# Gated delta rule on eight cores: decays as a running product on VectorE, blocks of the inverse placed by DMA, residual on VectorE

## The chip, the cores and the metric

One Trainium2 chip, all 8 cores. Each core runs the same program on its own share of the tokens. The metric is the device time in microseconds of the slowest core. Every tensor is float32. The engines are named as in the profile: PE is TensorE, DVE VectorE, ACT ScalarE, POOL GpSimd, SP the engine that issues every DMA of this kernel.

## What is computed

A layer of four sequences of 512 tokens with 256 features, in three parts:

```
xn = layernorm(x)
s  = gated_delta(xn)            # 16 key heads, 32 value heads, head size 128
g  = silu(mixture_of_8_experts_top2(xn) + shared_expert(xn))
x  = x + s * g
```

The recurrent part, for each value head, with S a 128x128 state that begins at zero:

```
mixed = silu(causal_conv4(xn @ W_qkv));  q, k, v = split(mixed)
q = l2norm(q) / sqrt(128);  k = l2norm(k);  beta = sigmoid(xn @ W_b)
g = -exp(A_log) * softplus(xn @ W_a + dt_bias)
for t:  S = S * exp(g_t)
        S = S + beta_t * outer(k_t, v_t - k_t @ S)
        o_t = q_t @ S
out = (rmsnorm(o) * norm_w * silu(xn @ W_z)) @ W_out
```

## The kernel before

Each core owns 256 output tokens (two of four chunks of 128) and recomputes the recurrence of the 512 tokens that end with them. The recurrence runs chunk by chunk. Within a chunk the tokens' mutual influence is a strictly triangular 128x128 matrix `bmat` (products of keys, times the decay between the two tokens, times beta), and the chunk's updates are (I + bmat)^-1 applied to the values less what the incoming state already holds. One "head" below is a key head: two value heads by four chunks, 8 such matrices (`U = 8`), and there are 16 heads.

For each head, in order:

- **Projection.** `project(h, j)` for k, q and two v (L409), the convolution on DVE (`taps`, L1336) after a first tap on ACT, silu on ACT, then transposes by PE (`k_by_token`, `v_by_token`).
- **Norm of the keys.** ACT squares k, PE sums over the features with a column of ones (`norms`, L424), DVE makes beta/|k|^2 (`k_beta`).
- **Decays.** POOL multiplies the log decays with a mask (`masked_decays`, L1630), PE sums them for each pair of tokens and adds a large negative number where the pair is in the future (`decays`, L480 and L482), ACT takes the exponential. POOL multiplies with beta (`decays_by_beta`), DVE multiplies with the key products of `k_products` (L454): that is `bmat` (`b_of_head`, L1370).
- **Inverse.** The 32x32 blocks on the diagonal are copied out of `bmat` by PE and ACT (`diagonal_blocks`, L488; `keep_blocks`, L993). POOL keeps their 8x8 blocks (`blocks8`, L1668), DVE packs these (`compact`, L1391), PE spreads their rows (`spread_rows`, L499), DVE inverts them by substitution (`substitute`, L1400 to L1416, a chain of small operations). Two merges (8 to 16, 16 to 32: `merge_w`, `merge_x` on PE, `take_merge` on ACT, `merge` on DVE) give inverted 32x32 blocks `xq` and their transposes `xqT`. Then 32 to 64 (`join_w`, `join_x`) and 64 to 128 (`halves_w` L572 and L573, `halves_x` L582 and L583), written straight into the two PSUM banks that PE has first filled with the diagonal and with zeros (`place_diagonal`, L539 to L543). ACT and DVE copy the two banks to `inv`.
- **Recurrence.** `state_weights` (L593) multiplies the inverse with decayed keys (`decayed_k` on POOL) to `wt`. For chunk i, `read_state` adds `inv * v` (L610) and `wt * state` (L622) in one PSUM tile, ACT copies it to `upd`, `add_to_state` (L641) and `new_state` on DVE (L1445) make the next state. `query_state` and `attend` give the outputs of the last two chunks.
- **Output.** Norm and gate on POOL, transposes, `project_out` (L688), a sum over heads on DVE.

The expert part (`hidden`, `down`) fills gaps at the beginning and the end. `load_scales` spreads the routing weights with 24 DMAs (L279).

Nothing schedules at run time. Every engine has one queue, and its order is written out as a list of steps, `for s in STEPS`, with `if live(s - 1): halves_w(s - 1)` and the like. In step s PE projects head s, inverts head s-1 and runs the recurrence of head s-1 (chunks 0 to 2) and s-2 (chunk 3). Waits are semaphores at the head of each function, and an engine that waits holds up all that is behind it in its own list.

## Time and profile before

| | |
|---|---|
| time, median of 3 runs | 901.82 us (869.29 to 932.6) |
| the profiled execution's own time | 878.18 us |
| its span on the slowest core (core 0) | 876.4 us |
| spans of the 8 cores | 862.5 to 876.4 us |
| mean granted TensorE clock, share of 2.4 GHz | 0.842 to 0.858 |
| PE busy | 817.3 us, 93% |
| DVE busy | 410.6 us, 47% |
| ACT busy | 279.3 us, 32% |
| POOL busy | 269.1 us, 31% |
| chain that ended last | PE 89%, DVE 5%, issue 3% |

The span is the time from the first to the last instruction of one core. Busy shares are means over the whole span. An fp32 matmul stands in the trace as two instructions, so that the counts of PE there are twice those in the code. The granted clock is what share of the full clock PE got in a stretch: 1.00 is 2.4 GHz, 0.50 is 1.2 GHz. Matmuls are pipelined: the start of the next row less the start of this one is what a row costs PE, and the duration printed beside it is some 0.17 us longer.

### The profile page before, as it was taken

The page shows a single profiled execution, that of the slowest core. Times are in us where ns is not written, and L with a number is a line of the kernel's source. Part 1 is how long each engine was busy: PE and PEld are TensorE (multiplying, and loading weights), DVE is VectorE, ACT ScalarE, POOL GpSimd, SP SyncE. Part 2 cuts the span into 40 slices and gives each one's busy share as a digit, 9 for nine tenths or more (in the row PEclk, how much of TensorE's full clock was granted, in tenths as well). Part 3 has the DMA queues.
Part 4 walks back from the last instruction along what each step waited for, and adds up shares of the span by engine and source line. Part 5 has one row for each costly group of instructions (what it writes and reads, how often), then busy time and mean ns, then how long its engine had stood idle before and what let it go on. Part 6 is the DMA issues. An engine that isn't in the chain of part 4 may idle for free.

```text
span 876.4 us, 23739 instructions; the slowest of 8 cores (862.5 to 876.4 us)
## 1 busy us (share of the span) xinstructions
PE 817.3 (93%) x9867; PEld 620.7 (71%) x9867; DVE 410.6 (47%) x930; ACT 279.3 (32%) x677; POOL 269.1 (31%) x357
## 2 busy tenths in 40 slices
PE   4997399989999999999998999999999999989997
PEld 3775277767767777767776777777777777857785
DVE  4546036372636546373637264553626263453411
ACT  3442025232332334232522234233512334232221
POOL 0232103333333332242333333332123333322301
PEclk9998569696989889696979788887858889796979
DMA  8124101010001000000001000000001000000000
GB/s 253 65 104 114 39 11 41 1 50 1 26 26 41 12 25 27 25 27 25 27 1 50 2 25 27 25 28 25 26 1 50 2 25 27 1 27 1 15 1 13
DMA packets 14661, 28.80 MB, mean 33 GB/s; under 512 B 1609, under 2 KB 7387, under 8 KB 14171
## 3 DMA queue, kind: packets, MB, share of 16 engines
q1 hardware_dynamic: 14555, 27.28, 10.1%
q8 instruction: 79, 1.29, 0.6%
q14 instruction: 27, 0.22, 0.1%
HBM read 27.00 MB, written 0.27 MB: 31 GB/s over the span
## 4 chain that ended last, share of the span: by engine, by line
PE 89%; DVE 5%; issue 3%; ACT 0%; POOL 0%; POOLq 0%; DVEq 0%; ACTq 0%
PE rps L409 15%; PE rps L573 4%; PE rps L572 4%; PE rps L583 4%; PE rps L582 4%; PE rps L610 4%; PE rps L369 4%; PE rps L454 4%; PE rps L593 3%; PE rps L641 3%; PE rps L480 3%; PE rps L515 3%; PE rps L507 3%; DVE x L1407 3%; PE rps L659 3%
## 5 line engine op out<-in xcount | busy, mean ns | idle before, releaser
L409 PE MATMUL rps<-xnT,w_in 128*128 128x512 f32 (+1 forms) x256 | 138.3, 673 | 0.0
L1336 DVE SCALAR_TENSOR_TENSOR conv<-rps,w_in,conv 128x509 f32<-128x509 f32 (+2 forms) x192 | 130.2, 678 | 6.2 <-ACT conv L956 1.7
L1727 POOL TENSOR_TENSOR gated<-o,z 128x512 f32<-128x512 f32 x16 | 21.9, 1369 | 243.4 <-DVE o L1459 243.4
L1668 POOL TENSOR_TENSOR bq<-bq,cst 128x256 f32<-128x256 f32 x16 | 11.6, 728 | 269.2 <-ACT bq L993 269.2
L1434 DVE COPY inv<-rps 128x512 f32<-128x512 f32 x16 | 11.1, 692 | 171.3 <-PE rps L583 171.3
L409 PEld LDWEIGHTS rps<-xnT,w_in 128*128 128x128 f32 x256 | 53.0, 229 | 35.6 <-issue 33.3
L1034 ACT ACTIVATE upd<-rps 128x256 f32<-128x256 f32 x64 | 24.6, 384 | 159.4 <-PE rps L622 82.8
L582 PEld LDWEIGHTS rps<-xq,wh 32*64 32x64 f32 x256 | 30.0, 164 | 27.3 <-issue 21.5
L1013 ACT ACTIVATE wh<-rps 64x512 f32<-64x512 f32 x16 | 9.5, 592 | 123.3 <-PE rps L573 123.3
L573 PE MATMUL rps<-xqT,bmat 32*64 32x32 f32 x256 | 47.3, 271 | 0.0
L610 PEld LDWEIGHTS rps<-v,inv 128*128 128x128 f32 x256 | 39.5, 208 | 10.7 <-issue 8.3
L572 PE MATMUL rps<-half,bmat 64*64 64x32 f32 x256 | 46.9, 270 | 0.1
L507 PEld LDWEIGHTS rps<-xqT,bqs 32*32 32x32 f32 x2048 | 21.3, 108 | 35.7 <-issue 35.7
L583 PE MATMUL rps<-half,wh 64*64 64x32 f32 x256 | 46.2, 267 | 0.0
L610 PE MATMUL rps<-v,inv 128*128 128x128 f32 x256 | 44.2, 299 | 1.8 <-DVE state L1449 1.0
L582 PE MATMUL rps<-xq,wh 32*64 32x32 f32 x256 | 45.6, 264 | 0.0
L1421 DVE TENSOR_TENSOR xq<-rps,xq 128x256 f32<-128x256 f32 x32 | 13.6, 425 | 66.4 <-PE rps L515 66.4
L1407 DVE TENSOR_TENSOR x<-x,t 128x48 f32<-128x48 f32 (+2 forms) x96 | 43.0, 448 | 3.3
L956 ACT ACTIVATE conv<-rps,w_in 128x512 f32<-128x512 f32 x64 | 40.3, 629 | 11.6 <-PE rps L409 11.6
L1640 POOL TENSOR_TENSOR decay_b<-decay,beta_k 128x512 f32<-128x512 f32 x32 | 33.3, 1063 | 30.1 <-DVE beta_k L1350 29.9
L507 PE MATMUL rps<-xqT,bqs 32*32 32x32 f32 x2048 | 24.6, 196 | 17.3 <-DVE xqT L1416 17.3
L1630 POOL TENSOR_TENSOR gm<-cst,g_all 128x512 f32<-128x512 f32 x32 | 33.1, 1039 | 21.1 <-DVE g_all L1288 13.8
(195 smaller groups left out, 1773.6 us busy)
## 6 DMA issues: line engine op xcount, KB each, us to landing
w_in<-in_w_in SPq DMA_DIRECT2D x16, 520.0 KB, 3.4
w_z<-in_w_z SPq DMA_DIRECT2D x16, 256.0 KB, 2.7
w_out<-in_w_out SPq DMA_DIRECT2D x16, 256.0 KB, 3.0
wd<-in_ffn_down SPq DMA_DIRECT2D x1, 2176.0 KB, 11.1
wg<-comb_rows SPq DMA_DIRECT2D x10, 128.0 KB, 8.9
wg<-in_ffn_gate SPq DMA_DIRECT2D x1, 1024.0 KB, 14.0
wu<-in_ffn_up SPq DMA_DIRECT2D x1, 1024.0 KB, 16.5
wg<-in_ffn_gate SPq DMA_DIRECT2D x1, 640.0 KB, 10.4
```

The lines of the kernel that those rows point to most:

```text
L369: done = nc.tensor.matmul(ps[HID_BANK[j % 2]][:, half_ * OUT_T:(half_ + 1) * OUT_T], w[:, j, k * P:(k + 1) * P], xnT[:, k, T0:T], start=(k ...
L409: done = nc.tensor.matmul(ps[PROJ_BANK[j]][:, 0:T - t0], w_in[h % 2][:, k * 4 * P + j * P:k * 4 * P + (j + 1) * P], xnT[:, k, t0:T], start ...
L454: done = nc.tensor.matmul(ps[K_BANK][:, cs], qkT[h % 2][:, 1, cs], qkT[h % 2][:, 1, cs], start=True, stop=True)
L507: done = nc.tensor.matmul(ps[TRI][rows, u * Q:(u + 1) * Q], bqs[rows, lv, u, :], xqT[h % 2][rows, u, :], start=True, stop=True)
L572: nc.tensor.matmul(ps[TRI][H:P, u * H:u * H + Q], bmat[h % 2][0:H, u, H:P], half[0:H, u, :], start=True, stop=True)
L573: done = nc.tensor.matmul(ps[TRI][H:P, u * H + Q:(u + 1) * H], bmat[h % 2][BLOCKS[1], u, H:P], xqT[h % 2][BLOCKS[1], u, :], start=True, st ...
L582: nc.tensor.matmul(to[0:H, at:at + Q], wh[BLOCKS[2], u, :], xq[h % 2][BLOCKS[2], u, :], start=True, stop=True)
L583: done = nc.tensor.matmul(to[0:H, at + Q:at + H], wh[H:P, u, :], half[H:P, u, :], start=True, stop=True)
L610: done = nc.tensor.matmul(ps[SCAN][:, g * P:(g + 1) * P], inv[h % 2][:, g * NC_ + i, :], v[h % 2][:, g * NC_ + i, :], start=(g == 0), stop ...
L956: nc.scalar.activation(conv[:, j, span(j)], src, ACT.Copy, scale=w_in[h % 2][:, TAPS + j * KC + KC - 1:TAPS + (j + 1) * KC]).then_inc(conv ...
L1336: nc.vector.scalar_tensor_tensor(dst, src, w_in[h % 2][:, k:k + 1], dst, ALU.mult, ALU.add).then_inc(tap_done, 1)
L1407: nc.vector.tensor_tensor(x8[:, :, k + 1:R], x8[:, :, k + 1:R], t8[:, :, k + 1:R], ALU.subtract).then_inc(x8_done, 1)
```

## The change

1. **Decays.** ACT takes exp(g) for each token at once. PE turns the table so that a row is one of the 128 units (head, value head, chunk); ACT copies it without its first token, which stays 0 (`take_rows`); SP stores it to HBM (`store_rows`) and, head by head, loads the head's 1,024 numbers into every partition (`load_rows`). DVE then makes the decay of every pair with one `tensor_tensor_scan`: along the tokens, state = state * step + start, where `starts` is the identity, so that row s begins with a 1 at token s and is 0 before it. The masked sums on POOL and PE and the exponential on ACT are gone.
2. **Norm of the keys.** From the transposed keys, squared on ACT with a running sum (four chunks), in place of one square and four PE products.
3. **Diagonal blocks.** Four DMAs inside SBUF copy the 32x32 blocks from `bmat` to `bq`, where PE and ACT did it.
4. **Inverse.** `inv` and `invT` are cleared once, by POOL. Six DMAs place the 32x32 diagonal blocks of each head (two into `invT`, four into `inv`). ACT places the joined 32x32 blocks. `halves_w` and `halves_x` are 8 products of 64x64 each, where each had 16 of 64x32. ACT copies the last quarter.
5. **Residual.** `wt`, `kg` and their work on PE, POOL and ACT are gone. For chunk i > 0 PE multiplies keys and state (`read_state`, one product of 256 columns), DVE forms v less gamma times that (`residual`, two operations), PE applies the inverse (`solve`).
6. **Order.** The lists of all five engines are written anew. The expert products keep their number.

The diff, cut to its core:

```diff
+            def store_rows():
+                sp.wait_ge(rows_out, 2)
+                sp.dma_start(g_rows.rearrange("(u t) -> u t", t=C), g_out[:, :]).then_inc(rows_stored, 16)
+            def load_rows(h):
+                if h == 0:
+                    sp.wait_ge(rows_stored, 16)
+                sp.wait_ge(decay_done, counts(h - 1)(1))
+                src = g_rows[h * U * C:(h + 1) * U * C].unsqueeze(0)
+                sp.dma_start(step_rows[h % 2][:, :], src.partition_broadcast(P)).then_inc(rows_in[h % 2], 16)
+            def diagonal_blocks(h):
+                ...
+                sp.wait_ge(b_done, c(2) + 2)
+                for rows in BLOCKS:
+                    sp.dma_start(bq[rows, :, :], bmat[h % 2][rows, :, rows]).then_inc(diag_in, 16)
+            def place(h):
+                ...
+                sp.wait_ge(xqT_done, c(XT) + XT)
+                for rows in BLOCKS[:2]:
+                    sp.dma_start(invT[rows, :, rows], xqT[h % 2][rows, :, :]).then_inc(half_in, 16)
+                for rows in BLOCKS[2:]:
+                    sp.dma_start(inv[h % 2][rows, :, rows], xq[h % 2][rows, :, :]).then_inc(half_in, 16)
+                for rows in BLOCKS[:2]:
+                    sp.dma_start(inv[h % 2][rows, :, rows], xq[h % 2][rows, :, :]).then_inc(inv_in, 16)
...
-            def decays(h, g):
-                nc.tensor.matmul(bank[:, :], cst[:, AFTER:AFTER + P], gm[h % 2][:, g * NC_:(g + 1) * NC_, :].rearrange("p u t -> p (u t)"),
-                                 start=True, stop=False)
-                nc.tensor.matmul(bank[:, C0 * C:NC_ * C].rearrange("p (u t) -> p u t", t=C), ident,
...
-            def place_diagonal(h):
...
             def halves_w(h):
-                pe.wait_ge(e_done, counts(h)(1) + 1)
+                pe.wait_ge(x32_done, c(3) + 3)
+                pe.wait_ge(half_in, c(64) + 64)
                 for u in range(U):
-                    nc.tensor.matmul(ps[TRI][H:P, u * H:u * H + Q], bmat[h % 2][0:H, u, H:P], half[0:H, u, :], start=True, stop=True)
-                    done = nc.tensor.matmul(ps[TRI][H:P, u * H + Q:(u + 1) * H], bmat[h % 2][BLOCKS[1], u, H:P], xqT[h % 2][BLOCKS[1], u, :],
+                    done = nc.tensor.matmul(ps[TRI][H:P, u * H:(u + 1) * H], bmat[h % 2][0:H, u, H:P], invT[0:H, u, :],
                                             start=True, stop=True)
...
-            def state_weights(h, g):
...
+            def read_state(h, i):
+                pe.wait_ge(st_done, c(5) + 2 * i - 1)
+                pe.wait_ge(upd_done, c(4) + i)
+                nc.tensor.matmul(ps[SCAN][:, 0:REP * P], qkT[h % 2][:, 1, i * C:(i + 1) * C], state[:, :], start=True, stop=True).then_inc(ks_ps, 1)
             def solve(h, i):
+                else:
+                    pe.wait_ge(r_done, c(6) + 2 * i)
                 for g in range(REP):
+                    rhs = resid[:, g * P:(g + 1) * P] if i else v[h % 2][:, g * NC_, :]
+                    done = nc.tensor.matmul(ps[SCAN][:, g * P:(g + 1) * P], inv[h % 2][:, g * NC_ + i, :], rhs, start=True, stop=True)
...
+            def decays(h):
+                dve.wait_ge(rows_in[h % 2], 16 * (h // 2 + 1))
+                dve.wait_ge(db_done, counts(h - 1)(2))
+                nc.vector.tensor_tensor_scan(decay[h % 2][:, :, :].rearrange("p u t -> p (u t)"), step_rows[h % 2][:, :], starts[:, :], 0.0,
+                                             ALU.mult, ALU.add).then_inc(decay_done, 1)
+            def residual(h, i):
+                dve.wait_ge(u_ps, c(4) + i)
+                dve.wait_ge(ks_ps, c(3) + i)
+                for g in range(REP):
+                    u = g * NC_ + i
+                    nc.vector.scalar_tensor_tensor(resid[:, g * P:(g + 1) * P], ps[SCAN][:, g * P:(g + 1) * P],
+                                                   col(h, NGAM, u), v[h % 2][:, u, :], ALU.mult, ALU.add).then_inc(r_done, 1)
```

The three places of the order that matter. First PE, from the first product of the 32-to-64 join to the key products of the next head. Before:

```order
L524 MATMUL rps<-xqT,bmat 32x32 x16
L539 MATMUL rps<-xq,cst 32x4x32 x4
L542 MATMUL rps<-xq,zeros 32x4x32 x2
L543 MATMUL rps<-zeros 64x4x64
...
L565 MATMUL rps<-xq,wq 32x32 x16
L424 MATMUL rps<-cst,conv 128x1 x2
L572 MATMUL rps<-half,bmat 64x32
L573 MATMUL rps<-xqT,bmat 64x32
...
L409 MATMUL rps<-xnT,w_in 128x512 x2
L582 MATMUL rps<-xq,wh 64x32
L583 MATMUL rps<-half,wh 64x32
...
L454 MATMUL rps<-qkT 128x128 x4
```

and now:

```order
L471 MATMUL rps<-xnT,w_in 128x512 x2
L561 MATMUL rps<-xqT,bmat 32x32 x16
L643 MATMUL rps<-upd,scores 128x128 x2
L482 MATMUL rps<-cst,conv 128x1 x2
L570 MATMUL rps<-wq,xq 32x32
L571 MATMUL rps<-xq,wq 32x32
L572 MATMUL rps<-xq,wq 32x32
...
L471 MATMUL rps<-xnT,w_in 128x512 x2
L580 MATMUL rps<-invT,bmat 64x64 x8
L514 MATMUL rps<-qkT 128x128 x4
L587 MATMUL rps<-inv,wh 64x64 x8
```

The placing of the diagonal is gone from PE, the halves are 8 and 8 products, and a projection or the key products stand ahead of, between and behind them.

Second DVE, from `b_of_head` of head s to the substitution. Before:

```order
L1370 TENSOR_TENSOR bmat<-rps,decay_b 128x512 x2
...
L1449 COPY state<-rps 128x256
L1386 TENSOR_TENSOR v<-rps,k_norm 128x512
L1391 TENSOR_REDUCE b<-bq 128x64
L1377 TENSOR_TENSOR scores<-rps,decay_b 128x512
L1386 TENSOR_TENSOR v<-rps,k_norm 128x512
L1445 SCALAR_TENSOR_TENSOR state<-state,prep,rps 128x128 x2
L1400 SCALAR_TENSOR_TENSOR x<-rps,neg_first,cst 128x8x7
```

and now:

```order
L1371 TENSOR_TENSOR bmat<-rps,decay_b 128x512 x2
...
L1452 COPY state<-rps 128x256
L1378 TENSOR_TENSOR scores<-rps,decay_b 128x512
L1436 SCALAR_TENSOR_TENSOR resid<-rps,prep,v 128x128 x2
L1393 TENSOR_REDUCE b<-bq 128x64
L1360 SCALAR_TENSOR_TENSOR decay<-step_rows,starts 128x1024
L1448 SCALAR_TENSOR_TENSOR state<-state,prep,rps 128x128 x2
L1471 TENSOR_TENSOR acc<-rps,acc 128x512
L1436 SCALAR_TENSOR_TENSOR resid<-rps,prep,v 128x128 x2
L1402 SCALAR_TENSOR_TENSOR x<-rps,neg_first,cst 128x8x7
```

The scan (L1360) of head s+1, the sum over heads (L1471) and two residuals (L1436) now stand between `b_of_head` and the substitution, with the packing (L1393), which needs the DMA of the diagonal blocks.

Third SP, one head in the middle of the kernel. Before three DMAs:

```order
L284 DMA w_in<-in_w_in 128x1040
L288 DMA w_z<-in_w_z 128x512
L292 DMA w_out<-in_w_out 128x512
```

and now fourteen:

```order
L317 DMA bq<-bmat 32x8x32 x4
L304 DMA w_z<-in_w_z 128x512
L308 DMA w_out<-in_w_out 128x512
L330 DMA invT<-xqT 32x8x32 x2
L332 DMA inv<-xq 32x8x32 x2
L334 DMA inv<-xq 32x8x32 x2
L300 DMA w_in<-in_w_in 128x1040
L295 DMA step_rows<-g_rows 128x1024
```

Each of the ten that move blocks has runs of 32 numbers, 128 bytes.

## Rows read from the trace of the kernel before

**Rows 1.** Part 1 of the page: busy time, share of the span, instructions.
```profile
PE 817.3 (93%) x9867; PEld 620.7 (71%) x9867; DVE 410.6 (47%) x930; ACT 279.3 (32%) x677; POOL 269.1 (31%) x357
```

**Rows 2.** Timeline, the rows of `spread_rows` (start, duration): first, second and last head.
```profile
69.83 1.02 PE L499 MATMUL rps<-b_rows,cst 128*128 128x448 f32 x2
...
134.98 0.92 PE L499 MATMUL rps<-b_rows,cst 128*128 128x448 f32 x2
...
810.90 0.92 PE L499 MATMUL rps<-b_rows,cst 128*128 128x448 f32 x2
```

**Rows 3.** Stretches, one head and its slow part: length, busy by engine, clock, DMA.
```profile
420.87:468.65 47.78, 47.78 (x607) 35.77 (x606) 24.44 (x51) 18.81 (x43) 16.02 (x20) 0.86 0.08 24
443.60:463.30 19.70, 19.70 (x115) 14.88 (x112) 6.53 (x11) 3.44 (x8) 5.41 (x7) 0.65 0.00 1
```

**Rows 4.** Stretches of PE work that the change removes or shortens.
```profile
419.58:420.87 1.29, 1.29 (x6) 0.77 (x5) 0.61 (x2) 0.00 (x0) 1.21 (x4) 1.00 0.00 0
438.13:438.94 0.81, 0.81 (x10) 0.81 (x9) 0.49 (x2) 0.50 (x3) 0.00 (x0) 1.00 0.00 0
461.98:463.31 1.33, 1.33 (x16) 0.80 (x15) 1.09 (x2) 1.01 (x4) 0.00 (x0) 1.00 0.00 0
439.98:443.59 3.61, 3.61 (x115) 2.35 (x108) 2.95 (x7) 2.33 (x8) 3.10 (x4) 1.00 0.02 5
444.12:448.02 3.90, 3.90 (x33) 3.18 (x32) 2.31 (x4) 0.00 (x0) 3.90 (x5) 0.90 0.02 4
```

**Rows 5.** Timeline of PE: a projection, then the small products of a merge.
```profile
479.99 1.88 PE L409 MATMUL rps<-xnT,w_in 128*128 128x512 f32 x4
481.80 0.75 PE L507 MATMUL rps<-xqT,bqs 32*32 32x32 f32 x64
```

**Rows 6.** Timeline of DVE within one head: start, duration, tile.
```profile
465.20 0.59 DVE L1391 TENSOR_REDUCE b<-bq 128x64 f32<-128x256 f32 x1
...
469.61 0.28 DVE L1400 SCALAR_TENSOR_TENSOR x<-rps,neg_first,cst 128x56 f32<-128x56 f32 x1
...
475.43 0.65 DVE L1468 TENSOR_TENSOR acc<-rps,acc 128x512 f32<-128x512 f32 x1
476.00 2.30 DVE L1336 SCALAR_TENSOR_TENSOR conv<-rps,w_in,conv 128x509 f32<-128x509 f32 x3
479.56 0.42 DVE L1421 TENSOR_TENSOR xq<-rps,xq 128x256 f32<-128x256 f32 x1 [1.26 <-PE rps L515]
...
480.39 0.57 DVE L1445 SCALAR_TENSOR_TENSOR state<-state,prep,rps 128x128 f32<-128x128 f32 x2
```

**Rows 7.** Tile wg: duration ns min/median/max of a DVE product, by size.
```profile
L1321 DVE TENSOR_TENSOR wu<-wu,wg x6: 681/950/956, 155.0 to 859.6; 128x768 f32<-128x768 f32 x5, 128x512 f32<-128x512 f32 x1
```

**Rows 8.** Page part 5: POOL's blocks8, mean ns of one, idle before it.
```profile
L1668 POOL TENSOR_TENSOR bq<-bq,cst 128x256 f32<-128x256 f32 x16 | 11.6, 728 | 269.2 <-ACT bq L993 269.2
```

**Rows 9.** Timeline of SP's queue: start and time to issue all 24.
```profile
68.92 13.38 SPq L279 DMA_DIRECT2D wg<-comb_rows  x24
```

**Rows 10.** DMA issues: count, KB each, median us from issue to landing.
```profile
wg<-comb_rows SPq DMA_DIRECT2D x10, 128.0 KB, 8.9
...
out<-acc SPq DMA_DIRECT2D x2, 128.0 KB, 1.8
...
wg<-comb_rows SPq DMA_DIRECT2D x2, 16.0 KB, 3.9
```

**Rows 11.** Line 1407, a step of the substitution: duration ns min/median/max.
```profile
L1407 DVE TENSOR_TENSOR x<-x,t x96: 174/304/952, 71.4 to 815.8; 128x48 f32<-128x48 f32 x16, 128x40 f32<-128x40 f32 x16, 128x32 f32<-128x32 f32 x16, 128x24 f32<-128x24 f32 x16
```

**Rows 12.** Stretches: PE idle and after it, a short idle, a third clock level.
```profile
86.90:101.80 14.90, 0.04 (x5) 0.01 (x1) 0.17 (x1) 2.17 (x5) 4.00 (x4) 0.56 0.28 59
101.80:124.00 22.20, 22.18 (x163) 15.04 (x163) 3.02 (x6) 2.29 (x4) 0.00 (x0) 0.50 0.01 1
470.00:475.00 5.00, 3.48 (x21) 2.82 (x19) 4.52 (x13) 1.01 (x3) 3.98 (x5) 1.00 0.11 9
620.00:635.00 15.00, 15.00 (x358) 11.03 (x358) 7.22 (x17) 8.04 (x24) 1.19 (x1) 0.81 0.13 38
```

More of the change, by code:

```diff
@@ L43 @@
 NL = len(LEVELS)
-BETA, GAM, WSUF, GAMC = range(4)
-KINDS = 4
+BETA, GAM, NGAM, WSUF, GAMC = range(5)
+KINDS = 5
 def constants():
@@ new lines, in _ @@
+                if s == -3:
+                    hidden(1)
+                if live(s) and s > 0:
+                    k_by_token(s)
+                if s == 1:
+                    merge_x(0, 1)
+                if s == -1:
+                    hidden(7)
+                if s == -2:
+                    decay_sums()
+                if s == 0:
+                    hidden(10)
+                if live(s - 2):
+                    solve(s - 2, 3)
+                if s == 17:
+                    down(0, 5)
@@ L789, in _ @@
+                if s == 1:
+                    solve(0, 1)
+                if s == -5:
+                    hidden(0)
+                if s == 17:
+                    down(1, 4)
+                if live(s - 2):
+                    project_out(s - 2)
+                if live(s - 1) and s > 1:
+                    read_state(s - 1, 2)
+                if s == -2:
+                    hidden(6)
+                if s == 1:
+                    add_to_state(0, 1)
                 if live(s) and s > 0:
-                    diagonal_blocks(s)
+                    spread_rows(s)
@@ new lines, in _ @@
+                if s == -5:
+                    statistics()
+                if live(s - 2):
+                    new_state(s - 2, 2)
+                    output(s - 2, 0)
+                if live(s) and s > 0:
+                    taps(s, 1)
+                if live(s - 1) and s > 1:
+                    merge(s - 1, 0)
+                if s == 1:
+                    merge(0, 0)
+                if live(s - 2):
+                    residual(s - 2, 3)
+                if s == -5:
+                    normalise()
@@ new lines, in _ @@
+                if live(s - 2) and s > 2:
+                    output(s - 2, 1)
+                if s == 2:
+                    output(0, 1)
+                if live(s):
+                    taps(s, 2)
+                if live(s - 1):
+                    scaled_v(s - 1, 1)
+                if s == 0:
+                    hidden_product(11)
+                if live(s):
+                    b_of_head(s, 0)
+                if s == 0:
+                    b_of_head(0, 1)
+                if live(s) and s > 0:
+                    b_of_head(s, 1)
+                    taps(s, 3)
@@ L1602, in _ @@
+                if live(s + 1) and s > -1:
+                    decays(s + 1)
             for i in range(NO):
```

1143 lines of the change are left out of this document (511 added, 632 removed).

## The prediction

> **What bounds the kernel now.** I read the busy shares first. PE is busy 93% of the span, no other engine half of it [rows 1], so the question is what PE's time is made of. Then the timeline, to see how the span divides. From the second head's `spread_rows` to the last one's there are 14 periods in 675.9 us, 48.3 us a head; ahead of the first lie 69.8 us, behind the last 65.5 us; the first period took 65.2 us [rows 2]. Then one head in the table of stretches: in 47.8 us PE has no gap at all, DVE is busy 24.4 us, ACT 18.8, POOL 16.0 [rows 3]. PE alone sets the period. Last the clock: in 19.7 us of that head the granted clock was 0.65, over the whole head 0.86 [rows 3]. At 1.00 throughout the same work would take 0.35 x 19.7 = 6.9 us less, 40.9 us. The slow part begins within the halves (their row still shows 0.90) and lasts through the projection and the second halves: many products of 32 columns, and PE never idle.
>
> **PE's work after the change.** By head, with prices near the full clock [rows 4]: two pairs of decay products, 2 x 1.29 = 2.6 us; the four sums of key squares, 0.8; the second `state_weights` with the diagonal blocks, 1.33, and the first `state_weights` again 0.77, together 2.1; placing the diagonal and joining, 3.61, of which I keep 0.6 for the 24 small products that stay (a merge's 32 take 0.75 with their tail [rows 5]), so 3.0; the first halves, 3.90 for 16 products, and the second alike, of which half remain, so 3.9. `read_state` exchanges two products of 128 columns for one of 256 and is left at nothing. Sum 12.4 us; 40.9 - 12.4 = 28.5 us of PE work a head at full clock. The 64x64 products are priced like the 64x32 ones (0.24 us each), as the time of these does not look like that of 32 columns; if the price went by columns, 3.9 us would come back.
>
> **DVE's work.** 24.4 us now [rows 3], less `half` 0.42 and the copy of half of `inv`, about 0.7; plus three residuals at the price of the state update of the same shape, 0.57 each [rows 6], 1.7 us; plus the scan of 1,024 elements. No row shows a scan. A plain product takes 681 ns for 512 elements and 956 for 768, that is 1.07 ns an element, hence 1.22 us for 1,024 [rows 7]: nothing suggests less. Each element needs the product and the sum of the one before it, so I take two turns an element, 2.4 us, which is my upper bound too. DVE comes to 27.4 us, just under PE. The Trainium skill ("DVE: opcode table, instruction layouts, handler registers and perf-mode slots", section 6, on feedback) says that the built-in scan runs at half throughput. By that rule the higher value stands; no row here shows a scan. With one turn an element the period below would be 1.2 us and the whole 18 us shorter.
>
> POOL loses `gm` and `kg` (four operations of about 1 us a head) and ACT the exponentials and the copies of `wt` and `inv` against the key squares and the small blocks; both stay below 20 us a head and cost nothing while they are not waited for.
>
> **The chain that replaces PE.** With 28.5 us of PE and 27.4 of DVE, the order decides. I follow one head from the end of one substitution to the end of the next, since it comes back to the same DVE queue:
>
> - Two merges. DVE does a state update 0.57, an output 0.42 (the size of the merge's sum), the key taps 2.3, merge and transpose 0.83 (479.56 to 480.39), residual 0.57 [rows 6]: 4.7. Then PE does the second merge, 0.7 [rows 5], ACT its copy, and `solve` comes between: 6.6 us until the second `merge_x` ends. The query taps lie beside this.
> - PE alone: two projections at 1.8, `join_w` 0.4, `join_x` 0.6 [rows 5], query norm 0.4 (half of 0.81), `attend` 0.5 and key products 1.0 (4 and 8 instructions where six of `state_weights` took 0.77), `halves_w` 1.95 (half of 3.90) [rows 4]: 8.45 us. `halves_w` comes 5.5 us into this. The fourth DMA of `place` is issued 2.6 us into it (0.9 for DVE's merge, three issues of 0.56), so a landing of up to 2.9 us is covered and each microsecond more is a wait; 0.1 with the value below.
> - `b_of_head` 1.3 us, then four DMAs in SBUF, `blocks8` 0.73 [rows 8], packing 0.59 [rows 6], 0.2 for hand-overs. SP takes 13.38 / 24 = 0.56 us for each issue of this kind [rows 9], so the last begins 1.7 us after the first. From issue to landing 16 KB of small pieces out of HBM took 3.9 us, 128 KB out of SBUF in long rows 1.8, 128 KB of small pieces 8.9 when 24 such transfers piled up [rows 10]. I take 3.0, between the first two, as source and target are SBUF and nothing piles up: 4.7 us in all, bounds 3.5 and 10.6. Leg 7.5 us.
> - Behind the packing on DVE: scan 2.4, state 0.6, sum over heads 0.65, residual 0.6: 4.25 us [rows 6]. Here the queue order costs, since `spread_rows` is ready sooner.
> - Substitution: 469.61 to 475.43, 5.8 us [rows 6]. One of its operations takes between 0.17 and 0.95 us for like sizes [rows 11], the long ones where POOL works beside DVE. With fewer POOL products beside it I take 5.3.
>
> Sum 6.6 + 8.55 + 7.5 + 4.25 + 5.3 = 32.2 us; with 1.3 us for falls of the clock around the halves, **33.5 us a head** against 48.3. PE then idles some 5 us a head in gaps of up to 2 us; 1.5 us of idling stood in a stretch where the clock stayed at 1.00 [rows 12].
>
> SP now issues 14 DMAs a head, 14 x 0.56 = 7.8 us of 33.5, not a bound. `load_scales` (13.4 us) stands between the diagonal blocks of head 1 and `place(1)`, which is wanted some 23 us later: covered. `load_rows(h + 3)` waits for a scan that ends before the next diagonal blocks are ready, so it delays none. The path that makes the rows (exponential, transpose, store, load) runs under the 17 expert products of the beginning.
>
> **The sum.** Beginning: 69.8 less four pairs of decay products, 5.2, and 0.8: 64 us. 15 periods of 33.5: 502.5. The first period before was 16.9 us longer than the others, with PE idle 14.9 us inside one function from 4.6 us after the last of the 24 DMAs of `load_scales` was issued, and cold after it [rows 2, 9, 12]; they are still there, so I keep 16.9. End: 65.5 less the 12.4 of PE work, plus three more hand-overs through residual and `solve`, some 1.2 us each, less what does not overlap: 54. Sum 637 us of span; the profiled execution lay 1.8 us over its span: 639. The median of the three runs before was 2.7% above the profiled one and the fastest 1% below it; I say **645 us**.
>
> **Rivals.**
>
> 1. *Landing is slow, clock holds.* Ten DMAs of 256 pieces of 128 bytes a head, where the kernel had none of that kind. Against: they come by fours and sixes, not by 24. At 8.9 us the chain grows by 5.9 in the diagonal leg and by 5.9 where `halves_w` waits for `place`: 45.3 us a head, 64 + 679.5 + 16.9 + 54 = 814, with the 1.8 us around the span **816 us**; a landing of 6 us gives 39.5 a head and 729. If instead the 64x64 products went by columns, `halves_w` would take 1.95 more: 35.5 a head, 669.
> 2. *A third clock level.* In 15 us of this trace the granted clock was 0.81 with PE busy throughout [rows 12]. If the dense new order kept it there, 28.5 us of PE work would be 35.2, and a period, with the PE parts of the chain (12 us) 2.8 longer and a little more waiting, about 36.5: 64 + 547.5 + 16.9 + 55 + 1.8, **685 us**. Against: the head above has 1.00 outside its slow part. The Trainium skill ("TensorE: Matmul & The Clock Gate", Part 1, on the peak-current limiter) says that an all-core kernel with dense matmuls should be budgeted at 1.95 GHz, which is this level.
> 3. *Slower than before.* The waits for DMAs, now at two places of every head on PE's own path (`halves_w`, and `spread_rows` behind the packing), become gaps of about 6 us, and PE gets 1.2 GHz after each: after the long gap 22.2 us of busy PE ran at 0.50 [rows 12]. With 8.9 us landing (45.3 us a head) the break-even is (876.4 - 64 - 16.9 - 54) / 15 = 49.4 us, so 4.1 us of PE's work done cold is enough; with half of it cold, 14.3 us, a head takes 59.6 and the kernel 64 + 894 + 16.9 + 54 + 1.8 = **1,031 us**. For: the clock fell before without any gap. Against: the fall came within long runs of 32-column products, most of which are gone, and denser products now stand between the rest.
>
> **How the numbers follow.** Forecast (period 30 to 37, 585 to 700 us): 0.62. Rival 1: 0.14. Rival 2: 0.09. Rival 3: 0.09. Below 585, which needs a period under 30 where PE's 28.5 stops: 0.03; the rest, between rival 1 and no change: 0.03. The range 590 to 750 holds the forecast but for its lowest part, rival 2 and some of rival 1. 2% is about what a measurement can tell here; faster by more than that takes all but rival 3 and a little of the rest: 0.88, the same 0.03, slower 0.09.
>
> **What would show it.** Right: rows of `spread_rows` 33 to 34 us apart; PE near 480 us busy at a mean clock above 0.93; the decay products gone; DVE above 75% busy; POOL's `blocks8` released by the DMA of `bq` about 4.7 us after the second `bmat`; the scan near 2.4 us; `halves_w` waiting for nothing. Wrong: `halves_w` or `blocks8` held by DMAs of 8 us and more, a granted clock of 0.50 in most of every head, 64x64 products near 0.5 us, or the 15 us stall at other heads too.

## The result and the profile after

The changed kernel takes 617.14 us (median of 4 runs, 607.34 to 621.69) against 889.28 us before (4 runs); ratio 0.7002, 95% interval 0.6769 to 0.7235. A second comparison gave 612.5 us against 874.16, ratio 0.6997 (0.6968 to 0.7026). Some executions of either kernel ran some per cent longer at a lower granted clock, and the ratios leave these out. Forecast: 645 us, range 590 to 750; 612.5 is 5% under it.

The page shows the slowest core of a profiled execution of 619.04 us, core 2. Its clock was lower than the others', so what follows reads core 0, whose span is 602.0 us. Span and busy times on the page, the counterpart of [rows 1]:

```profile
span 617.3 us, 20037 instructions; the slowest of 8 cores (597.7 to 617.3 us)
PE 537.8 (87%) x7916; PEld 403.4 (65%) x7916; DVE 413.2 (67%) x1011; ACT 259.5 (42%) x746; POOL 242.1 (39%) x296
```

Span and mean granted clock by core, two of the eight:

```profile
core 0: 602.0 us, clock 0.979
...
core 2: 617.3 us, clock 0.954
```

PE lost 280 us of busy time, DVE stayed where it was (two copies and slow small operations went, scans and residuals came). On core 0 the first `spread_rows` is at 63.3 us, the last at 548.1, the tail 54 us [rows 2]. Between lie a period of 30.7, one of 48.7, and thirteen of 31.2 on average. Twelve of these in the table of stretches (busy time with instructions, then granted clock, DMA share, GB/s):

```profile
core 0: us, PE busy (x) PEld busy (x) DVE busy (x) ACT busy (x) POOL busy (x), PEclk, DMA share, GB/s
174.45:548.07 373.62, 350.29 (x5761) 260.00 (x5760) 290.34 (x689) 179.52 (x528) 180.76 (x218) 1.00 0.24 59
```

Divided by 12: a period of 31.1 us, PE 29.2 of it, DVE 24.2, ACT and POOL 15 each. The clock is 1.00 in the mean, where it was 0.86 over a head before [rows 3]. PE idles 1.9 us a period; by the waits of PE from 174.4 to 548.1 us (waiting group and releaser: us in total, times, longest):

```profile
PE rps L633 <- ACT upd L1011: 10.3, 24, 0.6
PE rps L595 <- DVE state L1448: 4.6, 3, 2.2
PE rps L552 <- issue: 4.4, 5, 1.1
```

The largest lies inside the recurrence over the chunks: PE solves, ScalarE copies the solution (`upd`), and PE waits for the copy before it adds to the state. "Issue" is a stop that no semaphore ended; more on these in 3. The end of one head, on DVE, POOL and PE (start, duration, group, what ended an idle time):

```profile
391.57 0.73 POOL L1655 TENSOR_TENSOR bq<-bq,cst 128x256 f32<-128x256 f32 x1 [1.15 <-DMA bq<-bmat]
392.33 0.61 DVE L1393 TENSOR_REDUCE b<-bq 128x64 f32<-128x256 f32 x1 [0.45 <-POOL bq L1655]
392.86 2.28 DVE L1360 TENSOR_TENSOR_SCAN decay<-step_rows,starts 128x1024 f32<-128x1024 f32 x1
393.08 2.81 POOL L1662 TENSOR_TENSOR b_rows<-b,cst 128x448 f32<-128x448 f32 x1 [0.79 <-DVE b L1393]
393.81 1.89 PE L681 MATMUL rps<-w_out,gatedT 128*128 128x256 f32 x8
395.05 0.58 DVE L1448 SCALAR_TENSOR_TENSOR state<-state,prep,rps 128x128 f32<-128x128 f32 x2
395.69 0.70 PE L595 MATMUL rps<-state,qkT 128*128 128x256 f32 x2
396.22 0.92 PE L536 MATMUL rps<-b_rows,cst 128*128 128x448 f32 x2
```

What to see: the scan holds DVE until 395.1, so the state's update comes late, its end releasing `read_state` at 395.69, and POOL's `b_rows`, 0.96 us in the kernel before, takes 2.81 beside the scan. Yet PE does not stop: the 1.89 us of `project_out` cover just this. In this head the chain and PE's own work end together.

### The profile page after: what moved, and what is told of

It is laid out like the page before. It is cut to its first block, busy times and chain, and to the rows that moved or that the text cites. A ratio compares the mean times of both kernels' runs of the same rounds, so it can differ in the third digit from the quotient of the medians.

```text
span 617.3 us, 20037 instructions; the slowest of 8 cores (597.7 to 617.3 us)
## 1 busy us (share of the span) xinstructions
PE 537.8 (87%) x7916; PEld 403.4 (65%) x7916; DVE 413.2 (67%) x1011; ACT 259.5 (42%) x746; POOL 242.1 (39%) x296
## 4 chain that ended last, share of the span: by engine, by line
PE 70%; issue 8%; DMA 7%; DVE 5%; ACT 5%; SPq 3%; POOL 2%; ACTq 0%; DVEq 0%; POOLq 0%
PE rps L471 14%; PE rps L615 6%; PE rps L595 5%; PE rps L652 5%; PE rps L633 4%; PE rps L681 4%; PE rps L552 4%; PE rps L544 4%; DMA inv<-xq 3%; PE rps L580 3%; PE rps L514 3%; PE rps L587 3%; PE rps L643 2%; PE rps L624 2%; PE rps L536 2%
## 5 line engine op out<-in xcount | busy, mean ns | idle before, releaser
L1634 POOL TENSOR_TENSOR decay_b<-decay,beta_k 128x512 f32<-128x512 f32 x32 | 35.4, 1109 | 201.6 <-DVE beta_k L1342 201.6
L471 PEld LDWEIGHTS rps<-xnT,w_in 128*128 128x128 f32 x256 | 46.2, 200 | 33.0 <-issue 30.6
L1662 POOL TENSOR_TENSOR b_rows<-b,cst 128x448 f32<-128x448 f32 x16 | 41.2, 2576 | 13.6 <-DVE b L1393 13.6
L633 PE MATMUL rps<-upd,kw 128*128 128x128 f32 x192 | 32.1, 291 | 15.2 <-ACT upd L1011 15.2
L633 PEld LDWEIGHTS rps<-upd,kw 128*128 128x128 f32 x192 | 26.7, 193 | 28.1 <-issue 28.0
L1011 ACT ACTIVATE upd<-rps 128x256 f32<-128x256 f32 x64 | 24.7, 386 | 38.5 <-PE rps L615 38.5
L552 PE MATMUL rps<-xq,wq 32*32 32x32 f32 x2048 | 26.4, 195 | 14.7 <-issue 14.1
L1360 DVE TENSOR_TENSOR_SCAN decay<-step_rows,starts 128x1024 f32<-128x1024 f32 x16 | 36.8, 2300 | 3.0 <-DMA step_rows<-g_rows 3.0
L595 PE MATMUL rps<-state,qkT 128*128 128x256 f32 x96 | 34.1, 438 | 4.9 <-DVE state L1452 2.9
L552 PEld LDWEIGHTS rps<-xq,wq 32*32 32x32 f32 x2048 | 21.8, 106 | 22.9 <-issue 20.4
L1644 POOL TENSOR_TENSOR kw<-k_tok,wsuf_b 128x512 f32<-128x512 f32 x32 | 35.6, 1115 | 0.0
L652 PE MATMUL rps<-w_z,xnT 128*128 128x256 f32 x128 | 35.4, 400 | 0.0
L1436 DVE SCALAR_TENSOR_TENSOR resid<-rps,prep,v 128x128 f32<-128x128 f32 x96 | 28.7, 339 | 9.5 <-PE rps L595 8.6
```

What stands on the lines that cost most here:

```text
L471: done = nc.tensor.matmul(ps[PROJ_BANK[j]][:, 0:T - t0], w_in[h % 2][:, k * 4 * P + j * P:k * 4 * P + (j + 1) * P], xnT[:, k, t0:T], start ...
L552: done = nc.tensor.matmul(ps[TRI][rows, (U + u) * Q:(U + u + 1) * Q], wq[rows, u, :], xq[h % 2][rows, u, :], start=True, stop=True)
L595: nc.tensor.matmul(ps[SCAN][:, 0:REP * P], qkT[h % 2][:, 1, i * C:(i + 1) * C], state[:, :], start=True, stop=True).then_inc(ks_ps, 1)
L633: done = nc.tensor.matmul(ps[SCAN][:, (REP + g) * P:(REP + g + 1) * P], kw[h % 2][:, g * NC_ + i, :], upd[:, g * P:(g + 1) * P], start=Tru ...
L652: done = nc.tensor.matmul(ps[Z_BANK][:, i * D:(i + 1) * D], xnT[:, k, T0 + i * C:T0 + (i + 1) * C], w_z[h % 2][:, k, :], start=(k == 0), s ...
L1360: nc.vector.tensor_tensor_scan(decay[h % 2][:, :, :].rearrange("p u t -> p (u t)"), step_rows[h % 2][:, :], starts[:, :], 0.0, ALU.mult, A ...
```

## The experiments

Theory 1 was: *PE's work is the bound* (29.2 of 31.1 us), and most of the gain came from 64-column halves, by their count and by the clock. The rival was the prediction's own sum, *the chain through DVE, SP's DMAs and POOL*. All runs are on all eight cores; ratios are to the kernel before, with their 95% interval; the changed kernel's is 0.6997.

**1. `b_wide`: only the halves, in the kernel before.**

```
-  matmul(ps[TRI][H:P, u*H:u*H+Q],     bmat[0:H, u, H:P], half[0:H, u, :])
-  matmul(ps[TRI][H:P, u*H+Q:(u+1)*H], bmat[BLOCKS[1], u, H:P], xqT[BLOCKS[1], u, :])
+  matmul(ps[TRI][H:P, u*H:(u+1)*H],   bmat[0:H, u, H:P], cst[0:H, IDENT:IDENT+H])
   (halves_x in the same way, right side cst[H:P, IDENT+H:IDENT+P])
```

> The kernel before with one thing changed: its 32 products of 64x32 in the two halves are 16 of 64x64 whose right side is a piece of the constants (so the inverse's upper right quarter is not the wanted one; the work has the size it has in the changed kernel). Theory 1 (the long runs of 32-column products bring the clock down): the clock holds near 1.00, 3.9 us of count and 6.9 us of clock go, the period is about 37.5 us and the time near 735 us. Rival A (only the count matters, the clock falls all the same): period 44, time about 830 us. Rival B (price by columns, clock unchanged): no difference, 889 us.

Measured: 714.59 us, ratio 0.8168 (0.8131 to 0.8204). The twelve periods from the fourth on are 37.6 us in the mean. This one edit is worth 161 us, six tenths of the whole change. The kernel before, in the table of stretches, from the end of the first halves (the last of [rows 4]) over a projection, the second halves (which end at 457.28) and the key products to the second `state_weights`:

```profile
448.02:461.98 13.96, 13.96 (x63) 10.39 (x63) 3.04 (x5) 2.44 (x5) 1.07 (x2) 0.54 0.00 0
```

A stretch of `b_wide` that begins a little earlier, with the end of the join, and has both halves in it:

```profile
373.60:388.00 14.40, 14.40 (x157) 11.37 (x148) 9.39 (x16) 5.67 (x12) 8.93 (x11) 1.00 0.12 38
```

Before, these 14 us ran at 0.54 with PE never idle; with 64 columns PE is as busy and the clock stays 1.00. Three rows of its timeline, the first halves, the projection behind them, and the second `state_weights`:

```profile
374.99 1.14 PE L572 MATMUL rps<-cst,bmat 64*64 64x64 f32 x16
376.06 1.98 PE L409 MATMUL rps<-xnT,w_in 128*128 128x512 f32 x4
...
382.04 0.83 PE L591 MATMUL rps<-inv,kg 128*128 128x128 f32 x6
```

1.14 us for the eight products of one `halves_w` (two instructions each), against 3.90 for sixteen. From the start of the first halves to the second `state_weights` it is 382.04 - 374.99 = 7.05 us here and 461.98 - 444.12 = 17.86 before. The difference, 10.8 us, is all that a period lost (48.3 to 37.6). About 5.1 of it is count: while the clock was still 1.00, a product of the first halves began every 0.228 us, 3.65 for sixteen, against 1.07 for eight now, and that twice. The other 5.7 are the clock: the second halves took 5.55 us at half clock, and what lies between and behind them took up to twice its time. The edit changes the number of products, their columns and the alternation of 64-row and 32-row weights at once; which of these brought the clock down it does not say. Its result is not the layer's, as the right sides are constants.

**2. `a_narrow`: the change with the halves cut again to 32 columns.**

```
   for u in range(U):
-      matmul(ps[TRI][H:P, u*H:(u+1)*H], bmat[0:H, u, H:P], invT[0:H, u, :])
+      for n in range(0, H, Q):
+          matmul(ps[TRI][H:P, u*H+n:u*H+n+Q], bmat[0:H, u, H:P], invT[0:H, u, n:n+Q])
   (halves_x in the same way)
```

> The changed kernel with each 64x64 product of the two halves split into two of 32 columns: 32 products a head more than 16, the same result. By the prediction's price (a product costs the same at 32 and 64 columns, 0.24 us): 3.9 us a head more on TensorE, period 35.1, time about 677 us. If the price goes by columns: no change, 617 us. If on top of the count the granted clock falls again as in the kernel before (0.65 in 20 us of each head): 7 us a head more still, about 780 us.

Measured: 652.21 us, ratio 0.7448 (0.7408 to 0.7488): by the ratios 39 us more than the changed kernel. Neither price was right. Timeline of PE, core 0:

```profile
409.04 3.51 PE L471 MATMUL rps<-xnT,w_in 128*128 128x512 f32 x4
412.48 2.17 PE L581 MATMUL rps<-invT,bmat 64*64 64x32 f32 x32
```

Stretches of the same head:

```profile
409.00:411.50 2.50, 2.50 (x8) 0.97 (x4) 2.15 (x4) 1.71 (x7) 2.50 (x3) 0.57 0.56 70
418.00:423.00 5.00, 4.25 (x19) 3.53 (x18) 2.52 (x5) 1.98 (x4) 2.79 (x4) 0.66 0.40 79
```

Sixteen products of 32 columns take 2.17 us, eight of 64 take 1.14: the time goes by count (0.14 us each), 2.0 us a head. That is not the 0.24 us of the kernel before, whose halves alternated between weights of 64 and of 32 rows. And the clock falls again in some heads, though not where the halves alone are: here a projection of 1.98 us takes 3.51 just ahead of them. Over the twelve periods the clock is 0.92 to 0.98 on the eight cores (0.97 on core 0, period 33.0 us), far from the 0.86 of the kernel before. Of the 39 us, 2 to 16 by the core lie in the first two periods (38.5 and 56.9 us for 30.7 and 48.7 on core 0). So 32 columns with even weights bring back only a small part of the old clock; what else was needed for the fall to 0.54 stays open.

**3. `a_spread`: the 24 transfers of routing weights spread.**

```
-  if s == 5: load_scales()
+  if 5 <= s < 11: load_scales(part s - 5)      # four of the 24 each
   (the six routed_hidden move from s = 2..8 to s = 9..13)
```

> The changed kernel with the 24 transfers that copy the routing weights issued four per head over six heads instead of one behind the other, and the six products that use them seven heads later. Theory 1 (TensorE's two stops of 3.8 and 10.3 us inside the merges of the second period come from the traffic of the 24 transfers): that period falls from 48.7 us to about 32, the span of an undisturbed core from 602 to about 585, the time to about 600 us. Rival (the stops belong to that place of the program and not to the transfers): the period stays 48.7 us and the time 617 us. A third possibility: the stop is only cut in six, each group of four stopping TensorE for 2 to 3 us, and the sum stays.

Measured: 605.59 us, ratio 0.6915 (0.6878 to 0.6952), 1.2% under the changed kernel's, 7 us. The second period falls from 48.7 to 33.2 us on core 0. Timeline of the changed kernel, SP's queue and PE:

```profile
88.17 13.53 SPq L284 DMA_DIRECT2D wg<-comb_rows  x24
...
108.11 1.07 PE L544 MATMUL rps<-xqT,bqs 32*32 32x32 f32 x61 [3.75 <-issue]
122.36 0.32 PE L552 MATMUL rps<-xq,wq 32*32 32x32 f32 x6 [10.29 <-issue]
```

PE stops twice inside a function, released by no semaphore, between 3 and 21 us after the last of the transfers was issued. With them spread, PE's stops of this kind fall from 22.9 to 11.4 us on core 0, in nine pieces of up to 2.0. On five of the eight cores one longer stop comes back instead, 3.6 to 5.8 us long and 5 to 9 us behind the last group of four transfers. So theory 1 holds for the place, the third possibility for the rest: about half of the stopping time remains.

What is late is PE's own instruction stream, as the DMA packets in the traces show. Instructions come by queues of their own; of one of them the page of the changed kernel says (packets, MB, share):

```profile
q8 instruction: 64, 1.05, 0.7%
```

That is 64 packets of 16 KB for 16,404 instructions of PE, its sequencer's included, 256 a packet (258 in the kernel before and in `b_wide`). On core 0 none of them starts between 81.3 and 105.9 us, where the 24 transfers are moved; the one of 105.94 lands at 106.92, PE goes on at 108.11, runs 254 products and weight loads, and stops again at 112.07; the next is moved from 120.04 to 121.00, and PE goes on at 122.36. In all traces kept, all 130 such stops of over 2 us between the first and the last `spread_rows` end 1.2 to 1.7 us after one of these packets landed, and so do 477 of the 478 stops of 0.6 to 2 us (within 1.1 to 1.7). Why the packets come late behind the transfers, by a queue or by the engines that they share, the traces do not say.

**4. `a_scan` and `a_scan_b`: the scan out of the chain.** In the first the scan of the next head stands ahead of the second `merge`, in the other ahead of `b_of_head`.

```
-  if live(s + 1) and s > -1: decays(s + 1)      # behind compact(s)
+  if live(s) and s > 0: decays(s)               # a_scan:   ahead of merge(s - 1, 1)
+  if live(s + 1) and s > 0: decays(s + 1)       # a_scan_b: ahead of b_of_head(s, 0)
```

> The changed kernel with one thing moved: the scan of the next head stands on VectorE ahead of the second merge, where VectorE is idle for 2.2 us, instead of behind the packing of the 8x8 blocks. Theory 1 (TensorE's own work, 29.1 us busy of a 31.2 us period, is the bound, the chain through VectorE hardly): the period stays between 30.7 and 31.2 us, time 609 to 617 us; GpSimd's b_rows falls from 2.6 us to 1.0 all the same, since the scan no longer runs beside it. Rival (the chain through the scan sets the period, as the sum of the prediction had it): 2.3 us leave the chain, the period falls to TensorE's 29.1 us, time about 588 us.

> The changed kernel with the scan of the next head in another hole of VectorE: the 1.5 to 2.2 us in which it waits for the key products, ahead of bmat, so that no merge is held up (in the first place tried, ahead of the second merge, TensorE waited 0.4 us a head for the merge and 0.6 us for the DMAs of the halves behind it). Theory 1 (TensorE's 29.2 us of work and its waits of 1.9 us set the period; the scan behind the packing costs nothing that TensorE sees): no more than 0.2 us a head, 604 to 617 us, same as the changed kernel within 1%. Rival (the moved scan of the earlier run gained 2.3 us at one end and lost it at the merge): here only the gain is left, a period of about 30.0, time 15 us under the changed kernel.

Measured: 619.52 us, 0.7073 (0.7035 to 0.7111), and 614.17 us, 0.7018 (0.699 to 0.7046): no gain from either, and the first is 1% slower. `b_rows` went back to 0.96 us. Groups (busy us, mean ns, idle before) of the changed kernel:

```profile
L1662 POOL TENSOR_TENSOR b_rows<-b,cst 128x448 f32<-128x448 f32 x16 | 41.2, 2578 | 11.8 <-DVE b L1393 11.8
```

and of `a_scan_b`:

```profile
L1663 POOL TENSOR_TENSOR b_rows<-b,cst 128x448 f32<-128x448 f32 x16 | 15.3, 959 | 11.7 <-DVE b L1393 11.7
```

So 1.6 us of POOL left the chain. Of DVE's 2.3 us only a part did: in the means over twelve periods of core 0, `bmat` begins 0.8 us later behind the moved scan, the packing ends 0.7 later, and `b_rows` ends 1.0 us sooner, both counted from the last `spread_rows`. Twelve periods of `a_scan_b`:

```profile
175.72:549.66 373.94, 348.05 (x5762) 259.81 (x5761) 292.61 (x689) 179.29 (x528) 168.09 (x217) 1.00 0.25 60
```

31.2 us each. The time is the one that theory 1 expected, but the run decides less than it was meant to. PE got a wait that it did not have before, in the waits of these periods:

```profile
PE rps L671 <- POOL gated L1723: 5.5, 11, 1.0
```

In `a_scan` likewise `b_rows` was done 1.0 us sooner, and PE's waits for the merge (4.2 us) and for `inv` (7.4) came instead. So 1.0 us less in this chain gained nothing, while other waits of 0.4 to 0.9 us a head came in; that the chain is no bound by itself is not shown by these two.

**5. `a_scan2`: the scan twice.**

```
+  if h > 0: tensor_tensor_scan(decay[h % 2], step_rows[h % 2], starts, 0.0, mult, add)
   tensor_tensor_scan(decay[h % 2], step_rows[h % 2], starts, 0.0, mult, add)
```

> The changed kernel with the scan done twice from the second head on (2.3 us more on VectorE, in the same place behind the packing, GpSimd locked out beside it as beside the first). Theory 1 (VectorE has slack where the scan stands): moving the scan away gave nothing, so a part of the second one is absorbed too; 0.5 to 1.2 us a head, time 625 to 635 us. Rival (the chain through the scan is as long as TensorE's work, so that moving it away gave nothing only because TensorE stood behind it): 2.3 us a head, 34 us, time about 652 us.

Measured: 676.81 us, 0.7664 (0.761 to 0.7719), by the ratios 58 us over the changed kernel: more than either theory said. PE's largest waits over 12 periods:

```profile
PE rps L595 <- DVE state L1452: 33.1, 11, 3.7
PE rps L633 <- ACT upd L1011: 10.3, 24, 0.6
```

and these periods in the table of stretches:

```profile
187.18:606.96 419.78, 365.66 (x5762) 268.75 (x5760) 321.90 (x699) 179.27 (x528) 200.77 (x217) 0.96 0.20 52
```

The period is 35.0 us. `read_state` now waits 3.0 us a time for the state's update queued behind two scans, and with PE's gaps the clock falls to 0.96, so that the same work takes 30.5 us for 29.2. So the slack that theory 1 expected here does not exist: whatever the chain is longer shows in full, and more. Chain and PE are balanced at this point, as the eight rows above show.

**6. `a_pe2`: 1.98 us more for PE.**

```
+  for _ in range(2 if j == 3 and h > 0 else 1):     # in project(h, j)
```

> The changed kernel with one projection of each head (the last, four instructions, 1.98 us) done twice on TensorE, into the same bank, from the second head on. Theory 1 (TensorE's work is the bound): all of it shows, 15 x 1.98 = 30 us, time about 647 us. Rival (a chain through other engines is the bound, and TensorE's 2 us of idling a head absorb it): under 10 us.

Measured: 629.04 us, 0.7192 (0.7166 to 0.7219), by the ratios 17 us more than the changed kernel. Twelve periods:

```profile
179.83:568.56 388.73, 368.64 (x5809) 268.08 (x5808) 290.01 (x689) 179.30 (x528) 180.55 (x218) 1.00 0.25 57
```

The second pass adds 1.5 us of busy PE a head (30.7), not 1.98, and the period grows by 1.3 to 32.4. So 1.3 of 1.5 us show, as theory 1 said; the expected 1.98 had counted a row's duration, tail included, as if it were time.

**7. `a_diagpe`: the diagonal blocks through PE and ScalarE again.**

```
-  sp.dma_start(bq[rows, :, :], bmat[h % 2][rows, :, rows])     # four
+  matmul(ps[K_BANK][rows, 0:U*Q], identity block, bmat[h % 2][rows, :, rows])   # PE, behind solve(s - 1, 0)
+  activation(bq, ps[K_BANK][:, 0:U*Q], Copy)                   # ACT, behind take_updates(s - 1, 0)
```

> The changed kernel with one part undone: the four diagonal blocks go through TensorE (four products against the identity, about 0.4 us) and a copy on ScalarE (0.6 us), as in the kernel before, instead of through four DMAs. They are there about 1.2 us sooner. Theory 1 (TensorE's work is the bound): the period grows by the 0.4 us or less, as some of it falls into a wait of 0.65 us: time 615 to 624 us. Rival (the diagonal leg of the prediction's chain, 4.7 us of DMA, binds): the period falls by 1 us, time about 602 us.

Measured: 596.15 us, 0.6809 (0.6776 to 0.6842): 2.7% faster than the changed kernel, on the rival's side and past it. PE's products as a group:

```profile
L521 PE MATMUL rps<-bmat,cst 32*32 32x256 f32 x128 | 10.1, 386 | 0.0
```

PE's waits in 12 periods:

```profile
PE rps L576 <- DMA inv<-xq: 3.3, 7, 0.7
PE rps L629 <- ACT upd L1016: 2.8, 12, 0.5
PE rps L548 <- issue: 2.7, 3, 1.1
```

and the 12 periods, 30.6 us each:

```profile
172.97:539.76 366.79, 352.49 (x5857) 261.26 (x5856) 288.23 (x689) 183.52 (x540) 180.41 (x221) 1.00 0.20 56
```

The products fell into the hole of 0.65 us behind the solve: the wait for `upd` fell from 10.3 to 2.8 us, and PE's idling from 1.9 to 1.2 us a period, while its work grew by 0.2. The rival's reason, a shorter chain, does not account for this by itself: `b_rows` is done 0.9 us sooner here, hardly other than in `a_scan_b`, where the period stayed. Its share can be no more than PE's waits for the state behind the scan, 0.2 us a head in the mean of the eight cores, which are gone here; the wait for `upd` gave 0.6 and the stops 0.2. More is in the second period, 44.2 us instead of 48.7: PE's stops without a releaser, over the whole span, lie between 19.4 and 25.4 us on the eight cores of the changed kernel and between 11.7 and 18.2 here, with 64 DMAs fewer. That fewer small DMAs are the cause fits run 3; it was not separated from the rest of this edit.

**8. Combinations.** `a_fill_spread` has the spread of 3 and other PE work in the holes (`project_z`, `v_by_token`, half of `project_out`); `a_dpe_spread` is 3 with 7; `a_best` adds `a_scan_b`.

> The changed kernel with the 24 transfers spread over six heads, and four pieces of TensorE's work put where it waits 0.65 us for ScalarE's copy of an update: the first half of z behind the first solve, the values' transposes behind the first read of the state, and the output projection cut in two around the second update. Theory 1: a part of the 0.85 us a head that TensorE waits there goes, 0.5 x 15 = 7 us, on top of the 12 us of the spreading: time 597 to 600 us. Rival (the waits only move, to the residual and the state copies): 605 us.

> The changed kernel with both edits that gained: the 24 transfers spread over six heads, and the diagonal blocks through TensorE and ScalarE again. If the two gains (12 and 20 us) are separate things: about 32 us under the changed kernel, 585 us. If some of the second one was the second period's stop, which fell there from 48.7 to 44.2 us: about 27 us under it, 590 us.

> The last kernel with the scan ahead of bmat as well. Theory 1 (TensorE's work with the diagonal products is 29.4 us of a period of 30.6): at most 0.3 us a head more, 580 to 588 us, the same as the last kernel within 1%. Rival as above: 8 to 15 us faster than the last.

> The changed kernel unchanged, beside the next three on one chip, as their measure: 607 to 617 us.

Measured: `a_fill_spread` 608.38 us, 0.6921 (0.6869 to 0.6972), no better than 3 alone, as its rival said: PE's wait for `upd` is gone, 0.9 us a head in the mean of the eight cores, and waits for the state (1.0) and for the residual (0.3) stand in its place; `a_dpe_spread` 595.11 us, 0.6793 (0.6769 to 0.6817), short of both its sums; `a_best` 601.6 us, 0.6863 (0.683 to 0.6895), 1% worse; the changed kernel beside them 612.5 us, as expected. The two gains do not add: on cores 0 and 1 of `a_dpe_spread` the second period is down to 32 us, but one period, the seventh, takes 38.4, with a stop of the same kind in its timeline:

```profile
268.31 0.75 PE L541 MATMUL rps<-xqT,bqs 32*32 32x32 f32 x38 [6.93 <-issue]
```

The packet of instructions that ends it is moved from 266.16 to 267.12, some 12 us after the last group of transfers was issued. Seven of the eight cores have such a stop, of 2.4 to 9.7 us; on core 3, without it, the span is 568.7 us. Of all versions run, `a_dpe_spread` and `a_diagpe` are the fastest, 3% under the changed kernel; they can't be told apart.

## Why the prediction came out as it did

The forecast was nearer the truth in its total than in its reasons. Of the 33 us between 645 and 612.5 the period makes all, 15 times 33.5 less 31.2; that it came so near is in part luck, since the parts of its chain missed in both directions, and PE's idling is 1.9 us and not 5.

- **Beginning and end** (64 and 54 us): 63.3 and 54. Right.
- **The extra of 16.9 us**: 48.7 - 31.2 = 17.5, right in size on this core; on the eight cores the second period is 46.7 to 57.1 us. It comes in the second period and no longer in the first, since the transfers now stand behind the diagonal blocks of head 1 in SP's queue: issued from 88.17 us on, 25 us after the first `spread_rows`, where they began 0.9 us before it [rows 2, 9].
- **DVE's scan**, 2.4 us by the slower of two bounds: 2.28 in the timeline, 2.30 in the mean. The half-throughput rule of the Trainium skill ("DVE: opcode table, instruction layouts, handler registers and perf-mode slots", section 6) agrees with it.
- **DVE's work, 27.4 us a head**: 24.2. The new parts cost what was said; what stayed became cheaper. Group of the kernel before:

```profile
L1407 DVE TENSOR_TENSOR x<-x,t 128x48 f32<-128x48 f32 (+2 forms) x96 | 43.0, 448 | 3.3
```

and of the changed one:

```profile
L1409 DVE TENSOR_TENSOR x<-x,t 128x48 f32<-128x48 f32 (+2 forms) x96 | 18.2, 189 | 3.3
```

  That is 1.55 us a head, the long durations of [rows 11] gone with POOL's products beside them, where the text gave only 0.5 for the whole substitution; `beta_k` gave another 0.83 (994 to 167 ns).
- **PE's work, 28.5 us**: 29.2. Here two terms missed in opposite ways. The halves were said to save 3.9 us by keeping the price of 0.24 a product; run 1 has them save 5.1 at full clock, since the price itself fell from 0.23 to 0.13 from start to start. The rest of the change was said to save 8.5 us; `b_wide` has 36.6 us of PE a period at 0.97, some 35.4 at full clock, so that only 6.2 remain. The removed groups were priced about right. Counted from start to start, times the granted clock, in the mean of the eight cores, they give back 8.1 us a head from `b_wide` to the changed kernel: the decay products 2.5 (2.6 said), `state_weights` and the diagonal blocks 2.0 (2.1), the sums of squares 0.9 (0.8), placing and joining 2.8 (3.0). What was missed is that groups that stay cost some 1.9 us more: `read_state` and `solve` 0.6, "left at nothing", `q_products` 0.4, the projections 0.3, the values' transposes 0.2. A part of this is the tail ahead of PE's new waits, which this count takes in.
- **The clock, 6.9 us a head**: right for the changed kernel, whose twelve periods at 1.00 have all of it. Run 1 shows it in the kernel before (10.8 us a head less, of which 5.1 are count). The reason given, many products of 32 columns, is not borne out alone: in run 2 they bring the clock down to 0.92 to 0.98 only.
- **The chain, 32.2 us and 33.5 with clock**: core 0 between 365.83 and 397.18 has substitution 4.0 (5.3 predicted), merges 7.9 (6.6; 1.1 of it a stop without releaser), PE alone 8.2 (8.55), `b_of_head` to packing 6.9 (7.5), scan to residual 4.3 (4.25): 31.3. The landing of `bq` was mis-sized, 1.9 us for 3.0, and that of `inv` 2.0; `blocks8` begins 4.05 us after the second `bmat`, not 4.7. So the merges were under-sized by 1.3, most of it by that stop, and the substitution over-sized by as much. The 1.3 us for falls of the clock were not needed.

```profile
bq<-bmat SPq DMA_DIRECT2D x64, 32.0 KB, 1.9
inv<-xq SPq DMA_DIRECT2D x64, 32.0 KB, 2.0
```

- **What sets the period**: this step failed. The text let the chain decide and PE idle some 5 us a head. PE idles 1.9 us, 1.2 of it inside the recurrence. With `b_rows` done 1.0 us sooner the period stayed (run 4); with it done 0.9 sooner and a hole of PE's filled, the period fell by 0.6 (run 7); 1.5 us more of PE's work made it 1.3 longer (run 6). So PE's work and its waits for `upd` set the period. But the chain has no slack either: 2.3 us more of it made the period 3.9 longer (run 5), and the two runs that moved the scan brought new waits with them. The chain's sum came out near the period since both are about equally long; that the chain alone would let the period fall no further is not shown.
- **Signs**: the scan, the clock above 0.93 and `halves_w` with hardly a wait (2.3 us in all) came as said. The rows of `spread_rows` lie 31.2 us apart, not 33 to 34. PE's busy time, 480 said, is 538 on the page, as beginning and end were counted too low; DVE's share over the span is 67%, not above 75%, and 78% in the periods alone. The stop was seen at other heads only in pieces of about 1 us.
- **Rivals**: the slow landing and the slower-than-before case died together, with DMAs landing in 2 us. The level of 0.81, in the kernel before the clock of single stretches [rows 12], stands in no trace of the changed kernel or of its variants: over the twelve periods with PE busy 94% of the time all eight cores had 0.995 to 1.000. The Trainium skill ("TensorE: Matmul & The Clock Gate", Part 1, on the peak-current limiter) has 1.95 GHz budgeted for sustained dense matmuls on all cores; for this mix of products the trace differs, and the measurement decides.

## What to carry to other kernels

Before pricing removed work, look at what it does to the clock: here one pair of loops of small products cost 5.1 us a head by their count and as much again by slowing themselves and what followed, more than half of the gain of a large change. Where a chain and an engine's own order come out equal in length, an experiment must lengthen and shorten each, and look at where the wait went: moving the scan took away less of the chain than it seemed, and gave PE another wait. Look for the holes of half a microsecond on the bound engine: work put into one can be free, even work that a DMA had taken away (run 7), or only move the wait (`a_fill_spread`). And where an engine stops with no semaphore to name, look at the packets of its instructions.

## What was not expected of the hardware

- POOL makes almost no headway while DVE scans: `b_rows` takes 0.96 us alone and 2.81 beside a scan of 2.3, in each of the 14 heads where the two meet, and 0.96 again in all 16 when the scan is moved.
- A product's price on PE depends on its neighbours: from start to start, 64x32 products take 0.13 us each in a row of their kind, 0.23 where 64-row and 32-row weights alternate. That the alternation makes the difference was not tested.
- PE runs out of instructions behind a burst of 24 transfers of 128 KB and less: no packet of its instructions starts for 25 us, and it stops for up to 10 us on core 0 inside a run of small products, until 1.2 to 1.7 us after the next 16 KB packet, 256 instructions, has landed. Spreading the burst took half of the stops away.
- Four DMAs of 256 pieces of 128 bytes, SBUF to SBUF, landed in 1.9 us in the median.
